# Where a chunk's division, rounding and low part stand in the queues of a fused attention and feed-forward layer

### What does this kernel compute?

```python
xn = layernorm(x)                                  # (8, 2048, 512), f32
q, k, v = xn @ Wq.T, xn @ Wk.T, xn @ Wv.T
phi_q, phi_k = elu(q) + 1, elu(k) + 1              # heads of 32, chunks of 128 tokens
A = where(tril, phi_q @ phi_k.T, 0)                # inside a chunk
num = A @ v + phi_q @ S_prev                       # S_prev, Z_prev: sums over earlier chunks
den = A.sum(-1) + phi_q @ Z_prev + 1e-6
attn = (num / den) @ Wp.T + bp
xh = xn @ H                                        # Hadamard
scale = max(abs(xh), 1e-5) / 7                     # maximum over a token's features
ffn = (clip(round(xh / scale), -8, 7) * scale) @ ternary(W).T
out = x + attn + ffn
```

### What was edited?

In the chunk loop, VectorE divides chunk j behind the state addition of the same chunk instead of behind the masks of chunk j + 1, and the statistics of the next layer norm and the quantisation of tile 3 change places. ScalarE makes the high part of chunk j - 1 ahead of draining the feed-forward product of chunk j, and applies the next layer norm behind it. GpSimd makes the low part and adds the residual at the head of its loop, ahead of the state block and the feed-forward scaling. TensorE's queue is the same.

```diff
 # GpSimd
                 for j in range(TILES):
+                    if j:
+                        y_low(j - 1)
+                    if j > 1:
+                        add_residual(i, j - 2)
                     if j < TILES - 1:
                         block_state(j + 1)
-                    if j == 2 and not last:
-                        layer_norm_rstd(i + 1)
...
                     pool.tensor_tensor(ffn[:, j % 2, :], ffn[:, j % 2, :], ws_row[:], ALU.mult).then_inc(ffn_ready, 1)
-                    if j:
-                        y_low(j - 1)
-                    if j > 1:
-                        add_residual(i, j - 2)
+                    if j == 2 and not last:
+                        layer_norm_rstd(i + 1)
 # ScalarE
                 for j in range(TILES):
-                    if j == TILES - 1 and not last:
-                        for t in range(TILES):
-                            layer_norm_apply(i + 1, t)
...
                     if j == 0:
                         values(TILES - 1)
+                    else:
+                        y_high(j - 1)
+                    if j == TILES - 1 and not last:
+                        for t in range(TILES):
+                            layer_norm_apply(i + 1, t)
...
                     act.activation(ffn[:, j % 2, :], ps_o[:], ACT.Copy,
                                    scale=tok_scale[:, j:j + 1]).then_inc(ffn_drained, 1)
-                    if j:
-                        y_high(j - 1)
 # VectorE
                     if j >= 2:
                         add_projections(i, j - 2)
-                    if j:
-                        divide(j - 1)
+                    if j == 2 and not last:
+                        layer_norm_stats(i + 1, 0)
+                        layer_norm_stats(i + 1, 1)
+                    if j == TILES - 1 and not last:
+                        low_part(i + 1, 0)
+                        low_part(i + 1, 1)
+                    add_state(j)
+                    if j == 1:
+                        quantise(3)
                     if j == 2 and not last:
                         layer_norm_stats(i + 1, 2)
                         layer_norm_stats(i + 1, 3)
                         dve.wait_ge(ln_stats, 10 * (i + 1) + TILES)
-                    if j == TILES - 1 and not last:
-                        low_part(i + 1, 0)
-                        low_part(i + 1, 1)
-                    add_state(j)
-                    if j == 0:
-                        quantise(3)
-                    if j == 1 and not last:
-                        layer_norm_stats(i + 1, 0)
-                        layer_norm_stats(i + 1, 1)
+                    divide(j)
                     if j == 2 and not last:
                         layer_norm_variance(i + 1)
-                divide(TILES - 1)
```

### What does the profiler show before the change?

One profiled execution on the slowest core, in us unless ns is written; L12 is line 12 of the kernel. 1 busy time (PEld: TensorE's weight loads), 2 busy tenths in 40 slices (PEclk: granted clock), 3 DMA queues, 4 the chain that ended last, 5 costly groups with the idle time before them and its releaser, 6 DMA issues.

```text
span 2554.6 us, 62319 instructions
## 1 busy us (share of the span) xinstructions
PE 2307.0 (90%) x24658; PEld 1305.5 (51%) x24658; DVE 1683.6 (66%) x3146; ACT 1087.0 (43%) x1847; POOL 1061.6 (42%) x994
## 2 busy tenths in 40 slices
PE   5889988899888899888998889998889988899987
PEld 3555545555445555455554555544555545555544
DVE  7567666676566775666666667656667666676564
ACT  4344443444433444333444344444344443344432
POOL 3444334434345443344443443434444434534344
PEclk8999999999999999998999999999999999999999
DMA  2111101111011110111110111101111101111011
GB/s 104 35 51 50 33 33 33 50 50 50 16 33 50 50 50 30 34 36 50 50 33 33 33 50 50 50 19 41 39 50 50 38 28 33 50 50 50 25 33 43
DMA packets 59786, 107.67 MB, mean 42 GB/s; under 512 B 7792, under 2 KB 7920, under 8 KB 59760
## 3 DMA queue, kind: packets, MB, share of 16 engines
q1 hardware_dynamic: 59760, 107.30, 13.6%
HBM read 72.68 MB, written 34.60 MB: 42 GB/s over the span
## 4 chain that ended last, share of the span: by engine, by line
PE 69%; DVE 15%; issue 13%; ACT 1%; DVEq 0%; DMA 0%; POOL 0%; POOLq 0%; ACTq 0%
PE ps_r L783 33%; PE ps_o L783 19%; DVE a_sb L684 6%; DVE u_abs L655 3%; PE ps_y L937 3%; PE ps_r L903 3%; PE ps_y L918 3%; PE ps_r L748 2%; PE ps_o L965 2%; PE ps_y L826 1%; ACT u_odd L473 1%; PE ps_t L927 1%; DVE u_pair L648 1%; DVE u_inv L661 1%; PE ps_t L951 1%
## 5 line engine op out<-in xcount | busy, mean ns | idle before, releaser
L783 PE MATMUL ps_o<-wp_hi,y_hi 128*128 128x512 f16 x512 | 237.5, 464 | 198.5 <-issue 197.6
L333 POOL TENSOR_TENSOR xb<-both,xb 128x512 f32<-128x512 f32 x128 | 176.4, 1378 | 531.4 <-DVE both L540 531.4
L360 POOL TENSOR_TENSOR s_diag<-s_sum,head_block 128x512 f32<-128x512 f32 x128 | 176.8, 1381 | 429.8 <-DVE s_sum L705 429.8
L540 DVE SCALAR_TENSOR_TENSOR both<-ps_o,g_out,ffn 128x512 f32<-128x512 f32 x128 | 96.1, 751 | 374.0 <-PE ps_o L783 370.2
L444 ACT ACTIVATE phi_e<-ps_r,g_neg 128x512 f32<-128x512 f32 x256 | 175.9, 687 | 368.7 <-PE ps_r L783 368.7
L508 ACT ACTIVATE ffn<-ps_o,tok_scale 128x512 f32<-128x512 f32 x128 | 88.1, 688 | 552.4 <-PE ps_o L965 511.3
L684 DVE TENSOR_TENSOR a_sb<-ps_r,causal 128x512 f32<-128x512 f32 x512 | 316.3, 676 | 6.9 <-PE ps_r L903 5.4
L328 POOL TENSOR_TENSOR u_round<-u_pair 128x256 f32<-128x256 f32 x256 | 179.6, 728 | 286.4 <-DVE u_pair L648 286.4
L387 POOL TENSOR_TENSOR ffn<-ffn,ws_row 128x512 f32<-128x512 f32 x128 | 163.1, 1274 | 192.9 <-ACT ffn L508 192.9
L783 PE MATMUL ps_o<-wp_hi,y_lo 128*128 128x512 f16 x512 | 239.9, 469 | 0.0
L783 PE MATMUL ps_o<-wp_lo,y_hi 128*128 128x512 f16 x512 | 239.0, 467 | 0.0
(11 more groups left out here) (192 smaller groups left out, 4949.2 us busy)
## 6 DMA issues: line engine op xcount, KB each, us to landing
x_in<-in_L_attn_x_dram SPq DMA_DIRECT2D x32, 1024.0 KB, 5.3
z_cum<-den_rows SPq DMA_DIRECT2D x128, 256.0 KB, 4.8
out_dram<-xb SPq DMA_DIRECT2D x32, 1024.0 KB, 4.3
phi_q<-in_L_attn_Wq_dram SPq DMA_DIRECT2D x1, 1024.0 KB, 7.2
phi_k<-in_L_attn_Wk_dram SPq DMA_DIRECT2D x1, 1024.0 KB, 9.4
z_cum<-in_L_attn_Wv_dram SPq DMA_DIRECT2D x1, 1024.0 KB, 11.6
v_tok<-in_L_attn_Wp_dram SPq DMA_DIRECT2D x1, 1024.0 KB, 13.7
a_sb<-in_L_ffn_weight_dram SPq DMA_DIRECT2D x1, 1024.0 KB, 14.3
```

What stands on the lines that cost most here:

```text
L333: pool.tensor_tensor(xb[:, t, :], both[:, 0, :], xb[:, t, :], ALU.add).then_inc(o_ready, 1)
L360: pool.tensor_tensor(s_diag[:, j % 2, :].rearrange("p (c h n) -> p c h n", c=KC, h=HPB), s_sum[:, :, :].unsqueeze(2).broadcast_to([P, KC, ...
L540: dve.scalar_tensor_tensor(out=both[:, 0, :], in0=ps_o[:], scalar=g_out[:, 0:1], in1=ffn[:, t % 2, :], op0=ALU.mult, op1=ALU.add).then_inc ...
L783: mm = pe.matmul(psum, lhs, rhs, start=(n_at == 0), stop=(n_at == n_mm - 1))
```

### What were the times without the change?

| | before |
|---|---|
| time, median of 3 runs | 2548.05 us |
| the profiled execution's own time | 2556.34 us |
| its span | 2554.6 us |
| TensorE (PE) busy | 2307.0 us, 90% |
| VectorE (DVE) busy | 1683.6 us, 66% |
| ScalarE (ACT) busy | 1087.0 us, 43% |
| GpSimd (POOL) busy | 1061.6 us, 42% |
| mean granted clock of TensorE, as a share of full speed | 0.941 |
| one group in the middle (1228.72 to 1307.42) | 78.70 us, PE busy 72.07 us |

### What was expected?

TensorE was taken to bound the kernel; pauses removed (6.2 us) plus clock (4.35) less new stalls (2.2) gave 8.35 us a group, about 267 us over 32 groups, so 2281 us; predicted 2280 us, between 2225 and 2400.

### Did it help?

The edit saved 12.1% of the run time.

The kernel after takes 2244.52 us (median of four runs, 2243.59 to 2245.15) against 2549.85 us before (median of four runs, 2546.94 to 2567.46): a ratio of 0.879, with a 95% interval of 0.8749 to 0.883. That is about 305 us less, or, over the 30 groups between the first and the last start of the carry's reset (L613), 68.46 us for a group instead of 78.23.

What follows compares the result with a forecast made beforehand.

Steps and rivals of the forecast that it cites:

- Both pauses end with the low part on GpSimd, and go: TensorE's pauses before the output projections of chunks 0 and 1, 2.67 and 3.55 us, both go: 6.2 us a group.
- The order on the engines: Low part stands behind a state block and a feed-forward scaling on GpSimd, its division behind the next chunk's masks.
- The times of the new places: On VectorE, chunk 0 divided at about 1263.9, chunk 1 at about 1270; both low parts ready before TensorE asks.
- The clock stays up, worth 4.35 us a group: With TensorE busy, projections of chunks 0 and 1 take 2.59 us instead of 4.25 and 5.28: 1.66 + 2.69 us.
- New waits of about 1.1 us each before the feed-forward products of chunks 2 and 3, 2.2 us together: Those products wait for an addition behind the masks on VectorE, which gains work between masks: 2.2 us a group lost.
- the prediction's case of 2420 us: New stalls lower TensorE's clock as the old pauses did, leaving only 4.0 us a group: 2420 us.
- The quantisation of tile 3 counts only as a cost in its new place: On VectorE in chunk 1, a quantisation now stands before the next chunk's masks; counted within the 2.2 us of new stalls.
- The sum, 8.35 us a group: Per group 6.2 + 4.35 - 2.2 = 8.35 us, about 267 us over 32 groups.
- The prediction's way to a slower kernel: Masks, division, addition (3.9 us) exposed in three chunks, 11.7 against 6.2 us, clock low: 2724 us; slower given 0.05.

### Why was the prediction right, and where its terms were off?

The kernel became faster, from 2549.85 to 2244.52 us; 2280 us was predicted, with a range of 2225 to 2400 us. The main cause of the gain is that the low f16 part of a chunk's divided values no longer stands behind other work on GpSimd, so that TensorE no longer pauses in front of the output projections of chunks 0 and 1; the lower clock that followed those pauses went with them. With the rounding (ScalarE's high part) and the low part moved to the front, and VectorE's queue left as it was, the kernel took 2302.75 us: 251 of the 305 us.

- *Both pauses end with the low part on GpSimd, and go.* Right. With rounding and low part moved as just said, the pauses of 2.67 and 3.55 us fell to 0.68 us and nothing. With VectorE's queue alone changed (early division, later quantisation of tile 3), pauses of 1.99 and 4.14 us were left and the kernel took 2482.2 us, 71 us less than before.
- *The order on the engines.* The prediction named the queue ahead of the low part and the late division together and did not weigh them. GpSimd's order carries most: alone it gave 2453.82 us, both pauses as good as gone (0.68 us and none), though TensorE waited 4.70 us for rounded activations, since ScalarE still stood at the next norm, whose scale now comes last. ScalarE's order alone lost 42 us (2595.68 us). Beside GpSimd's it is worth 151 us (2453.82 to 2302.75), as it takes away that 4.70 us wait; the two moves need each other.
- *The times of the new places.* Chunk 0's division was put at about 1263.9 and chunk 1's at about 1270 on the old time axis. Shifted by the start of chunk 0's scores (1256.64 before, 1106.97 after), that is 1114.2 and 1120.3; measured 1114.33 and 1121.16, the second 0.8 us late.
- *The clock stays up, worth 4.35 us a group.* Right in kind, too large. With the old order kept and the pauses filled with extra matmuls, the clock stayed at 1.00 and the mean group fell from 78.23 to 74.66 us: 3.57 us, about 37% of the whole gain of 9.77 us a group. The 4.35 us came from one group that was 0.47 us slower (78.70 us) than the mean. It also compared the projections with 2.59 us, which is what one behind running work takes in that list; one behind a pause is counted there to the end of its last matmul, 2.75 us at full clock, so that 0.16 us of each was no loss. Without these two, 3.56 us are left of the 4.35.
- *New waits of about 1.1 us each before the feed-forward products of chunks 2 and 3, 2.2 us together.* They came where they were put, behind masks and addition on VectorE, at 1.19 and 0.41 us: 1.60 us. Neither lowered the clock, so the prediction's case of 2420 us, in which they do, did not arise.
- *The quantisation of tile 3 counts only as a cost in its new place.* This is the step that the prediction had wrong: it put at nothing what the move frees in the old place, and that is 1.00 us a group. Before, chunk 1's masks stood directly behind this quantisation, and TensorE waited between the matmuls of chunk 1's values for one mask after the other: 2.03 us from the first of them to the next instruction (1267.48 to 1269.51), and 1.03 us after (1117.83 to 1118.86). It was 1.03 us too with VectorE's queue alone changed, and 2.04 with ScalarE's and GpSimd's alone; ahead of these masks only the quantisation has left VectorE's queue.
- *The sum, 8.35 us a group.* Measured 9.77 us. Counted from one start on TensorE to the next, as means of all groups but the last: the two pauses were 6.55 us, the clock 3.57 (from the filled kernel), the freed masks 1.00, and a short third wait for a low part, that of chunk 2, was 0.15; against them the new waits are 1.48. Together that is 9.79 us. The clock was put too high and the freed masks were left out, and these two errors partly cancel, so that the sum came this near is in part luck.

The quantisation of tile 3 and chunk 1's masks on VectorE, then chunk 1's values (ps_y) and the next scores on TensorE, before:

```profile
1265.11 1.60 DVE L668 TENSOR_SCALAR u_round<-u_round,u_mul 128x512 f32<-128x512 f32 x1
1266.63 2.47 DVE L684 TENSOR_TENSOR a_sb<-ps_r,causal 128x512 f32<-128x512 f32 x4
...
1267.48 0.91 PE L937 MATMUL ps_y<-a_sb,v_tok 128*32 128x128 f32 x16
1268.56 0.43 PE L937 MATMUL ps_y<-a_sb,v_tok 128*32 128x128 f32 x8 [0.17 <-DVE a_sb L684]
1269.16 0.43 PE L937 MATMUL ps_y<-a_sb,v_tok 128*32 128x128 f32 x8 [0.17 <-DVE a_sb L684]
1269.51 1.17 PE L903 MATMUL ps_r<-phi_q,phi_k 32*128 32x128 f32 x32
```

The same after, where the masks wait for the scores and no longer for VectorE:

```profile
1115.30 2.48 DVE L684 TENSOR_TENSOR a_sb<-ps_r,causal 128x512 f32<-128x512 f32 x4 [0.28 <-PE ps_r L901]
...
1117.83 1.10 PE L935 MATMUL ps_y<-a_sb,v_tok 128*32 128x128 f32 x32
1118.86 1.17 PE L901 MATMUL ps_r<-phi_q,phi_k 32*128 32x128 f32 x32
```

What is left of the gain once rounding and low part stand first is VectorE's order: 2302.75 to 2244.52 us, 58 us, or 1.9 us a group. Counted in the same way, 0.84 us of it are the rest of chunk 0's pause, 1.00 the masks of chunk 1, freed by the quantisation's move, and 1.55 the waits for the next norm at the group's end; the two additions take 1.48 back. Which of VectorE's moves takes away the 0.84 and the 1.55 us was not tried. The prediction's way to a slower kernel, with masks, division and addition exposed in three chunks, did not come about: the two exposed waits are 1.60 us together, not 11.7.

### What carries over to other kernels?

When the busiest engine pauses at an operand, follow the operand back to the engine that makes it last and read what stands ahead of it in that queue: here what stood ahead of the low part on GpSimd (two instructions of 1.27 us for chunk 0) mattered more than the late division that seemed to be the start of the chain. Reorder the queues together: ScalarE's part of a good reordering lost 1.7% by itself, because the next norm, moved back, then stood ahead of a draining that GpSimd waited for. When an instruction is moved in a queue, count what it frees where it stood as well as what it costs where it goes. And price a pause of TensorE with the matmuls behind it, over the mean of all groups rather than one.

### What did the runs show of the hardware?

The clock fell behind pauses of TensorE, and not from the work around them: with the order of before and the pauses filled with matmuls, it stayed at 1.00. In a middle group of the kernel with VectorE's queue alone changed, the granted clock over the projection behind the pause of 4.14 us was 0.62, and that projection took 4.44 us; behind the pause of 1.99 us it was 1.00 and the projection took 2.59:

```profile
1156.86:1159.45 2.59, 2.59 (x13) 1.26 (x14) 2.59 (x5) 0.00 (x0) 0.00 (x0) 1.00 0.00 0
1168.65:1173.09 4.44, 4.44 (x14) 1.82 (x15) 3.08 (x5) 1.00 (x2) 1.13 (x1) 0.62 0.00 0
```

The length of the pause alone does not decide it. In the same kernel the projection behind the first pause was slow (3.80 to 4.27 us) in 8 of 31 groups (all but the kernel's last), though that pause was no longer in these. In the kernel before, the projection behind the pause of about 2.67 us was slow in all 31 groups, and with ScalarE's order alone changed, behind a pause of the same 2.67 us, in only 10 of 31. And in 4 of 31 groups of the kernel before, the projection behind the longer pause of about 3.55 us ran at full clock, as in this one (chain that ended last: start us, us, what):

```profile
576.96 3.54 issue
580.51 2.75 PE ps_o L783 x12
```

The Trainium skill, on the page "TensorE: Matmul & The Clock Gate", section "Part 1: The HAM clock gate", says that an idle array is given 1.2 GHz instead of 2.4. The trace agrees on the two levels: in the slow stretch of the kernel before, matmuls of 512 columns started 0.43 us apart, and 0.216 us in the kernel after. Not expected was where the clock fell in the kernel before: not in the pause of 2.67 us itself, but 1.08 us after TensorE had started again. From 1273.69 to 1274.77 the granted clock was 1.00, and over the rest of that projection 0.50:

```profile
1273.69:1274.77 1.08, 1.08 (x5) 0.49 (x6) 0.00 (x0) 0.00 (x0) 0.00 (x0) 1.00 0.00 0
1274.77:1277.94 3.17, 3.17 (x9) 1.43 (x8) 0.00 (x0) 0.00 (x0) 0.00 (x0) 0.50 0.00 0
```

A low part ready to be made does not pass what stands ahead of it. The Trainium skill, "PSUM — Partial Sum Buffer", section "Engine vs sequencer instructions", calls the queues of ScalarE, VectorE and GpSimd strict FIFO, and the trace agrees: with VectorE's queue alone changed, the high part that chunk 0's low part needs was ready at 1153.51. A state block was running on GpSimd then; the scaling behind it started at 1154.20, and the low part, ready before that, began only at 1155.43, as the scaling ended.
